# A graph transformer block on one core: order of work and waits in six stages

## The chip, the cores and the metric

The kernel runs on one core of a Trainium2 chip. The metric is device time of one execution in microseconds, the median of several runs. The profile is of one further execution.

## The reference

The input is 1250 nodes with 1024 features and 20,000 edges. After a layernorm, a two-layer graph network (GraphSAGE, mean over neighbours) and a linear-kernel attention with 16 heads of 64 and 256 features run on the same input, and both are added to x; then comes a quantised feed-forward network with a convolution along the nodes.

```python
def sage_layer(h, src, dst, deg_inv, W_self, W_neigh, b):
    agg = segment_sum(h[src], dst, num_segments=h.shape[0])
    return h @ W_self + (agg * deg_inv[:, None]) @ W_neigh + b

# graph network, on xn = layernorm(x)
h = relu(sage_layer(xn, ..., W_self0, W_neigh0, b0))
gnn = sage_layer(h, ..., W_self1, W_neigh1, b1)

# attention
q, k, v = split(xn @ w_qkv, 3)                      # 16 heads
f = lambda x: exp(x @ proj - max(x @ proj))         # 256 features
kv, k_sum = f(k).T @ v, sum(f(k))
mix = (f(q) @ kv / (f(q) @ k_sum + 1e-6)) @ w_out + b_out

x = x + gnn + mix
# feed-forward: rows to int8 range, weights to -1, 0, 1, conv of 3 nodes, silu
h = silu(conv1d(bit_linear(layernorm(x), w1)))
out = x + bit_linear(h, w2)
```

## The kernel before

All engines run programs of their own, written out by hand, with semaphores between them. The work is cut into 10 tiles of 125 nodes (`NT`), 8 chunks of 128 features (`KC`), and panels of 256 columns (`PW`). Exact float products are made of three passes: each operand is split into a high and a low part, ScalarE (ACT) casts the high part, VectorE (DVE) or GpSimd (POOL) subtracts for the low part, and TensorE (PE) does high x high, high x low and low x high (lines 144 to 146). So before each product stands a chain: landing, cast, subtraction.

The stages follow one another in `program`:

- `stage_nodes`: layernorm of the tiles, turning them (`turned_rest`, `turned_top`) for the products, the values V (`keep_v`), and from the edge list (`sources`) the adjacency, built window by window (`window`, `odd`).
- `stage_sage0`: the first graph layer. Per 128 columns f of the output PE makes own products s = W_self x, the neighbours' products p, and the aggregation n over the adjacency. `split_ws` splits the own weights, `keep_p` stores and splits the neighbours' products, `sum_totals` and `step` compute the step of the ternary weights of the feed-forward network; PE sums the totals over partitions with one small matmul.
- `stage_attention`: eight pairs of heads. `project` makes z of the features, `add_kv` adds a tile's keys times values, `turn_q` turns a tile of query features, `multiply` makes the output of two tiles, `some` makes the next pair's q and k between these. POOL splits the features of k (`att_k_hi`, `att_k_lo`) and the output (`split_att`). After the last pair's queries PE makes the first 6 (`FILL`) of the 10 tiles of p = h W_neigh1 of the second layer; nothing of the next pair stands between the last queries. The panel `wn` of these weights is split on ACT and DVE.
- `stage_sage1`: the second graph layer, four panels j. In each, PE makes the rest of the p tiles, then for t = 0 to 9 the own product s(t) (24 matmuls) and the aggregation a(t) over the adjacency (20 matmuls); DVE adds both and the x tile into `mid`. The adjacency comes back from DRAM in five pairs of tiles by POOL's queue, tile t needs pair t // 2. SP issues, in this order, the own weights, the biases, two x tiles, then `load_next` (both next weight panels, 1 MB each), then per tile t the store of `mid` and the x tile t + 2.
- `stage_tail`: output projection, layernorm, and the quantised feed-forward network in five groups g of 250 nodes; per tile DVE does `add`, `norm`, `codes_of`, `codes2`; `scale_h` scales the hidden values of a group, `convolve` and silu follow, and PE needs the scaled values to free its banks for the next product.

The lines that the change touches at its centre are these of the second layer's POOL and SP programs:

```python
for i in range(PAIRS):
    if i == BIAS_AFTER:
        pool.wait_ge(bias_in, 32)
        nc.gpsimd.tensor_tensor(bias[:, :], bias[:, :], bias2[:, :], ALU.add).then_inc(bias_ready, 1)
    spread_dma(pool, adj[:, i, :, :].bitcast(F32), adj_dram[:, :, 2 * i * M:2 * (i + 1) * M], adj_in[i])
```

## Time and profile before

| | |
|---|---|
| median of 3 runs | 1503.41 us (1502.73 to 1504.62) |
| profiled execution, own time | 1512.12 us |
| its span, first to last instruction | 1510.3 us |
| mean granted clock of TensorE | 0.986 |
| busy: PE, DVE, ACT, POOL | 1429.1 (95%), 738.3 (49%), 604.2 (40%), 310.6 (21%) us |
| DMA | 140.39 MB, mean 93 GB/s |

Busy time is time in which an instruction of that engine ran. With PE at 95%, what other engines do counts only where PE waits for it. The profiled execution is one run of the program, with its own time; the parts of its span are what the rows below show. A granted clock of 1.00 is 2.4 GHz, one of 0.50 is 1.2 GHz, and a window with another value mixes both.

### The profile page before, as it was taken

The page shows a single profiled execution, that of the slowest core. Times are in us where ns is not written, and L with a number is a line of the kernel's source. Part 1 is how long each engine was busy: PE and PEld are TensorE (multiplying, and loading weights), DVE is VectorE, ACT ScalarE, POOL GpSimd, SP SyncE. Part 2 cuts the span into 40 slices and gives each one's busy share as a digit, 9 for nine tenths or more (in the row PEclk, how much of TensorE's full clock was granted, in tenths as well). Part 3 has the DMA queues.
Part 4 walks back from the last instruction along what each step waited for, and adds up shares of the span by engine and source line. Part 5 has one row for each costly group of instructions (what it writes and reads, how often), then busy time and mean ns, then how long its engine had stood idle before and what let it go on. Part 6 is the DMA issues. An engine that isn't in the chain of part 4 may idle for free. (4 is left out here: it accounts for less than half of the span.)

```text
span 1510.3 us, 25268 instructions
## 1 busy us (share of the span) xinstructions
PE 1429.1 (95%) x9800; PEld 1352.4 (90%) x9802; DVE 738.3 (49%) x1513; ACT 604.2 (40%) x1333; POOL 310.6 (21%) x349
## 2 busy tenths in 40 slices
PE   6999999999999899999999999877999999998996
PEld 5799999999999899999999998777999999876774
DVE  7677233131412365765765766512131223367677
ACT  3378312121322366766766766410111111214444
POOL 2011000000000337447447446220000000000012
PEclk9999999999999999999999999898999999999999
DMA  9241623231323502202202204484121122563323
GB/s 233 39 102 36 209 76 105 70 110 63 119 62 111 152 8 80 66 29 80 66 29 80 63 18 162 172 213 116 54 67 59 59 64 78 146 194 82 83 60 104
DMA packets 138930, 140.39 MB, mean 93 GB/s; under 512 B 41177, under 2 KB 126083, under 8 KB 138446
## 3 DMA queue, kind: packets, MB, share of 16 engines
q1 hardware_dynamic: 133707, 119.93, 27.2%
q0 software_dynamic: 5120, 19.06, 4.6%
q8 instruction: 68, 1.11, 0.3%
q14 instruction: 35, 0.29, 0.1%
HBM read 94.77 MB, written 44.19 MB: 92 GB/s over the span
## 5 line engine op out<-in xcount | busy, mean ns | idle before, releaser
L1304 ACT ACTIVATE att_feat<-att_ps_z,att_neg_max 125x256 f32<-125x256 f32 x320 | 132.4, 480 | 115.4 <-DVE att_neg_max L1424 59.5
L1424 DVE TENSOR_REDUCE att_neg_max<-att_ps_z 125x2 f32<-125x512 f32 x160 | 103.2, 683 | 57.0 <-PE att_ps_z L1547 56.2
L1251 POOL TENSOR_TENSOR att_k_lo<-att_feat,att_k_hi 125x512 fp32r<-125x512 f32 x80 | 108.1, 1372 | 3.2
L144 PE MATMUL sage_ps_s<-late_ws_hi,turned_hi 128*125 128x256 f32 x320 | 92.2, 288 | 12.4 <-DVE sage_mid L1841 12.1
L1794 ACT ACTIVATE sage_mean<-sage_ps_a,all_inv_col 125x256 f32<-125x256 f32 x40 | 19.0, 475 | 200.6 <-PE sage_ps_a L1882 200.6
L1880 PE MATMUL sage_ps_a<-late_p,late_adj 125*125 125x256 f32 x400 | 97.0, 282 | 1.9 <-DMA late_adj<-adj_dram 1.9
L1882 PE MATMUL sage_ps_a<-late_p,late_adj 125*125 125x256 f32 x400 | 96.7, 281 | 0.0
L144 PE MATMUL sage_ps_p<-graph_wide_hi,turned_hi 128*125 128x256 f32 x320 | 90.1, 281 | 4.1 <-DVE sage_p_lo L917 2.0
L145 PE MATMUL sage_ps_s<-late_ws_lo,turned_hi 128*125 128x256 f32 x320 | 91.7, 286 | 0.0
L146 PE MATMUL sage_ps_s<-late_ws_hi,turned_lo 128*125 128x256 f32 x320 | 91.6, 286 | 0.0
L145 PE MATMUL sage_ps_p<-graph_wide_lo,turned_hi 128*125 128x256 f32 x320 | 89.8, 281 | 0.0
L146 PE MATMUL sage_ps_p<-graph_wide_hi,turned_lo 128*125 128x256 f32 x320 | 89.7, 280 | 0.0
L1057 PE MATMUL sage_ps_n<-graph_adj,sage_p_lo 125*128 125x418 f32 (+1 forms) x240 | 84.5, 352 | 0.0
L1055 PE MATMUL sage_ps_n<-graph_adj,sage_p_hi 125*128 125x418 f32 (+1 forms) x240 | 84.4, 352 | 0.0
L1237 POOL CAST att_v_hi<-att_raw_v 125x1280 fp32r<-125x1280 f32 x8 | 10.1, 1262 | 357.9 <-DMA att_raw_v<-v 347.3
L1836 DVE TENSOR_TENSOR sage_mean<-sage_mean,sage_x_in 125x256 f32<-125x256 f32 x40 | 17.0, 426 | 129.3 <-ACT sage_mean L1794 129.2
L144 PE MATMUL sage_ps_p<-late_wn_hi,turned_hi 128*125 128x256 f32 x272 | 76.5, 281 | 1.6 <-DVEq L1854 1.6
L1880 PEld LDWEIGHTS sage_ps_a<-late_p,late_adj 125*125 125x125 f32 x400 | 74.7, 187 | 2.1 <-issue 2.1
L145 PE MATMUL sage_ps_p<-late_wn_lo,turned_hi 128*125 128x256 f32 x272 | 76.2, 280 | 0.0
L146 PE MATMUL sage_ps_p<-late_wn_hi,turned_lo 128*125 128x256 f32 x272 | 76.2, 280 | 0.0
L1882 PEld LDWEIGHTS sage_ps_a<-late_p,late_adj 125*125 125x125 f32 x400 | 74.6, 187 | 0.0
L144 PEld LDWEIGHTS sage_ps_s<-late_ws_hi,turned_hi 128*125 128x125 f32 x320 | 61.4, 192 | 13.0 <-DVE sage_mid L1841 12.5
(328 smaller groups left out, 4543.3 us busy)
## 6 DMA issues: line engine op xcount, KB each, us to landing
sage_raw_f<-in_L_ffn_w SPq DMA_DIRECT2D x16, 512.0 KB, 4.0
adj_dram<-graph_adj SPq DMA_DIRECT2D x1, 5468.8 KB
late_adj<-adj_dram POOLq DMA_DIRECT2D x5, 1093.8 KB, 18.4
att_raw_v<-v SPq DMA_DIRECT2D x8, 625.0 KB
oT_hi<-att_att_hi SPq DMA_DIRECT2D x40, 125.0 KB, 1.7
oT_lo<-att_att_lo SPq DMA_DIRECT2D x40, 125.0 KB, 2.0
sage_x_in<-in_x SPq DMA_DIRECT2D x40, 125.0 KB
mid<-sage_mid SPq DMA_DIRECT2D x40, 125.0 KB
```

Of the source, the lines that this page charges most:

```text
L144: pe.matmul(out, lh, rh, start=first, stop=False)
L145: pe.matmul(out, lh, rl, start=False, stop=False)
L146: last = pe.matmul(out, ll, rh, start=False, stop=final)
L1055: pe.matmul(ps_n[t][:, 0:WIDTH[t]], p_hi[0:M, a, at], adj[0:M, a, cols(t)], start=(a == 0), stop=False)
L1057: last = pe.matmul(ps_n[t][:, 0:WIDTH[t]], p_lo[0:M, a, at], adj[0:M, a, cols(t)], start=False, stop=(a == NT - 1))
L1251: nc.gpsimd.tensor_tensor(k_lo[0:M, t % 2, :], feat[0:M, t % 2, :], k_hi[0:M, t % 2, :].bitcast(F32), ALU.subtract).then_inc(k_ready, 1)
L1304: last = nc.scalar.activation(feat[0:M, t % 2, h * NF:(h + 1) * NF], ps_z[t % 2][0:M, h * NF:(h + 1) * NF], ACT.Exp, bias=neg_max[0:M, t % ...
L1424: nc.vector.tensor_reduce(neg_max[0:M, t % 2, :], ps_z[t % 2][0:M, :].rearrange("p (h f) -> p h f", h=2), AX_X, ALU.max, negate=True).then ...
L1794: nc.scalar.activation(mean[0:M, t % 2, :], ps_a[t % 2][0:M, 0:PW], ACT.Copy, scale=inv_col[0:M, t:t + 1]).then_inc(mean_ready, 1)
L1836: nc.vector.tensor_tensor(mean[0:M, t % 2, :], mean[0:M, t % 2, :], x_in[0:M, t % 2, :], ALU.add).then_inc(sum_ready, 1)
L1880: pe.matmul(ps_a[t % 2][0:M, 0:PW], adj[0:M, t // 2, a, of(t)], p_hi[a], start=(a == 0), stop=False)
L1882: last = pe.matmul(ps_a[t % 2][0:M, 0:PW], adj[0:M, t // 2, a, of(t)], p_lo[a], start=False, stop=(a == NT - 1))
```

## The change

1. `stage_nodes`: on DVE `sources(0)` goes behind `turned_rest(6)`, `moments(6)`, `layernorm(6)`, `turned_rest(7)` and `split_w(1)`. On ACT `turned_top(8)` and `keep_v(7)` go ahead of the first windows, `turned_top(9)` ahead of the third.
2. `stage_sage0`: `split_ws(0)` and `split_ws(1)` go behind `keep_p(4)` and `keep_p(7)`; the step of the ternary weights and PE's small matmul go from f = 4 to f = 3.
3. `add_kv` waits for the high part of k only, does four matmuls, and waits for the low part ahead of the last two; the second `add_kv` of a step goes behind `some("q", ..., False)`.
4. The first three tiles of the second layer go, in halves of 12 matmuls, between the last pair's queries (`EARLY = 3`), with their casts and splits; the split of `wn` goes from s = 2 to s = 1 on DVE.
5. POOL issues the first two adjacency pairs in the attention stage (`ADJ_EARLY = 2`), then in the second layer the sum of the biases, then pair 2; pairs 3 and 4 wait for the aggregation of tiles 0 and 2. SP issues `load_next` at t = 2, behind two stores and two x tiles, in each of the panels.
6. `stage_tail`: for odd t `scale_h(g, 0)` and `scale_h(g, 1)` go ahead of `codes2` and `add(t, 0)`.

```diff
@@ stage_nodes, DVE
-            sources(0)
             turned_rest(6)
             moments(6)
             layernorm(6)
             turned_rest(7)
             split_w(1)
+            sources(0)
@@ stage_nodes, ACT
+            turned_top(8)
+            keep_v(7)
             act.wait_ge(iota_ready, 2)
             for w in range(AHEAD):
+                if w == AHEAD - 1:
+                    turned_top(9)
                 odd(w)
                 odd_hot(w)
-            turned_top(8)
-            keep_v(7)
-            turned_top(9)
@@ stage_sage0, ACT and DVE (each: no split_ws ahead of the loop)
+        WS_AFTER = (4, 7)
                     for n in range(f // 2 * NT, (f // 2 + 1) * NT):
                         keep_p(n)
+                        if n in WS_AFTER:
+                            split_ws(WS_AFTER.index(n))
@@ stage_sage0, DVE
-                if f == 4:
-                    step()
                 if f == 3:
                     sum_totals()
+                    step()
@@ stage_sage0, PE, from the head of f == 4 to behind the own products of f == 3
+                if f == 3:
+                    pe.wait_ge(total_ready, 1)
+                    pe.wait_ge(p_ready, 2 * NT)
+                    nc.tensor.matmul(ps_p[1][:, 300:302], ones_r[:, :].bitcast(F32), total[:, :],
+                                     start=True, stop=True).then_inc(total_summed, 1)
@@ stage_attention, add_kv
-                pe.wait_ge(k_ready, hp * NT + (t + 3))
-                for h in range(2):
-                    at = slice(h * NF, (h + 1) * NF)
-                    for n, (l, r) in enumerate(((v_hi, k_hi), (v_lo, k_hi), (v_hi, k_lo))):
+                pe.wait_ge((k_even_ready, k_odd_ready)[t % 2], hp * STEPS + (t // 2 + 1))
+                for n, (l, r) in enumerate(((v_hi, k_hi), (v_lo, k_hi), (v_hi, k_lo))):
+                    if n == 2:
+                        pe.wait_ge(k_ready, hp * NT + (t + 3))
+                    for h in range(2):
+                        at = slice(h * NF, (h + 1) * NF)
@@ stage_attention, PE, the last pair's queries
+            def fill(t, first, end):
+                if first == 0:
+                    if t == 0:
+                        pe.wait_ge(wn_ready, 1)
+                        pe.wait_ge(t_ready["q"], HP * 2 * CT)
+                    pe.wait_ge(h_in[((t + 1) * M - 1) // CW], 32)
+                    if t >= 2:
+                        pe.wait_ge(p_ready, t - 1)
+                out = ps_g[t % 2][0:M, 0:PW]
+                for k in range(first, end):
+                    ...
                         if not last:
                             some("k", hp + 1, s, True)
+                        elif s >= STEPS - EARLY:
+                            fill(s - (STEPS - EARLY), 0, KC // 2)
                     if s == 1:
                         turn_kv(hp)
                     if s >= 2:
                         multiply(hp, s - 2)
                     if not last:
                         some("k", hp + 1, s, False)
+                    elif s >= STEPS - EARLY:
+                        fill(s - (STEPS - EARLY), KC // 2, KC)
@@ stage_attention, POOL
             for s in (2, 3, 4):
                 split_att(HP - 1, s)
+            pool.wait_ge(z_done, HP * 2 * NT)
+            pool.wait_ge(g_done["q"], HP * CT)
+            for i in range(ADJ_EARLY):
+                spread_dma(pool, adj[:, i, :, :].bitcast(F32), adj_dram[:, :, 2 * i * M:2 * (i + 1) * M], adj_in[i])
@@ stage_sage1, SP
-                else:
-                    load_next(j)
                 for t in range(NT):
+                    if not last and t == NEXT_AFTER:
+                        load_next(j)
@@ stage_sage1, POOL
-            for i in range(PAIRS):
-                if i == BIAS_AFTER:
-                    pool.wait_ge(bias_in, 32)
-                    nc.gpsimd.tensor_tensor(bias[:, :], bias[:, :], bias2[:, :], ALU.add).then_inc(bias_ready, 1)
+            pool.wait_ge(bias_in, 32)
+            nc.gpsimd.tensor_tensor(bias[:, :], bias[:, :], bias2[:, :], ALU.add).then_inc(bias_ready, 1)
+            for i in range(ADJ_EARLY, PAIRS):
+                if i > ADJ_EARLY:
+                    pool.wait_ge(agg_done, 2 * (i - ADJ_EARLY) - 1)
@@ stage_tail, DVE
             for t in range(3, NT):
                 if t % 2:
                     g = (t - 3) // 2
+                    scale_h(g, 0)
+                    scale_h(g, 1)
                     if g >= 1:
                         codes2(2 * g - 2)
                     add(t, 0)
-                    hidden(g)
+                    hidden(g, begun=True)
```

Three places as the programs have them. PE in the last pair's queries, at a step s with s >= 2: before, the turn of the query features (`att_ps_t`) is followed by `multiply` (`att_ps_o`).

```order
L1547 MATMUL att_ps_z<-att_pj_lo,att_qT_6414 125x256
L1574 MATMUL att_ps_t<-all_ident,att_feat 128x125 x8
L144 MATMUL att_ps_o<-att_qf_hi,att_kv_hi 128x250
L145 MATMUL att_ps_o<-att_qf_lo,att_kv_hi 128x250
L146 MATMUL att_ps_o<-att_qf_hi,att_kv_lo 128x250
L144 MATMUL att_ps_o<-att_qf_hi,att_kv_hi 128x250
```

In the change the first 12 matmuls of a tile of the second layer (`att_ps_g` of `late_wn`) stand there, `multiply` behind them, and 12 more behind that.

```order
L1560 MATMUL att_ps_z<-att_pj_lo,att_qT_6414 125x256
L1588 MATMUL att_ps_t<-all_ident,att_feat 128x125 x8
L1624 MATMUL att_ps_g<-late_wn_hi,turned_hi 125x256
L1625 MATMUL att_ps_g<-late_wn_lo,turned_hi 125x256
L1626 MATMUL att_ps_g<-late_wn_hi,turned_lo 125x256
L1624 MATMUL att_ps_g<-late_wn_hi,turned_hi 125x256
```

What moved: six halves of 12 matmuls from behind the last `multiply` to both sides of `multiply` in steps 2 to 4.

POOL at the end of attention, before: the last output's split, the change of stage, three pairs of the adjacency, the sum of the biases.

```order
L1231 TENSOR_TENSOR att_att_lo<-att_att,att_att_hi 128x250
L1080 UNCONDITIONAL_BRANCH
L1765 UNCONDITIONAL_BRANCH
L120 DMA late_adj<-adj_dram 112x10x250
L121 DMA late_adj<-adj_dram 13x10x250
L120 DMA late_adj<-adj_dram 112x10x250
L121 DMA late_adj<-adj_dram 13x10x250
L120 DMA late_adj<-adj_dram 112x10x250
L121 DMA late_adj<-adj_dram 13x10x250
L1771 TENSOR_TENSOR sage_bias<-sage_bias,sage_bias_13640 128x1024
```

And in the change:

```order
L1236 TENSOR_TENSOR att_att_lo<-att_att,att_att_hi 128x250
L120 DMA late_adj<-adj_dram 112x10x250
L121 DMA late_adj<-adj_dram 13x10x250
L120 DMA late_adj<-adj_dram 112x10x250
L121 DMA late_adj<-adj_dram 13x10x250
L1084 UNCONDITIONAL_BRANCH
L1795 UNCONDITIONAL_BRANCH
L1799 TENSOR_TENSOR sage_bias<-sage_bias,sage_bias_13726 128x1024
L120 DMA late_adj<-adj_dram 112x10x250
```

What moved: two pairs ahead of the change of stage (the branches), and the sum of the biases ahead of the third pair. SP in the first panel, before:

```order
L1759 ISA
L1711 ISA
L1711 DMA later_next_raw<-in_L_gnn_W_neigh 128x8x256
L1711 DMA late_raw_s<-in_L_gnn_W_self 128x8x256
L1752 ISA
L1753 ISA
L1753 DMA mid<-sage_mid 125x256
```

And in the change, one store and one x tile further on:

```order
L1783 ISA
L1783 DMA mid<-sage_mid 125x256
L1749 ISA
L1749 DMA sage_x_in<-in_x 125x256
L1759 REGISTER_ALU
L1741 ISA
L1741 DMA later_next_raw<-in_L_gnn_W_neigh 128x8x256
L1741 DMA late_raw_s<-in_L_gnn_W_self 128x8x256
```

What moved: the two panels of weights behind two stores and two x tiles.

DVE in the tail, group g = 1 to 3, before: the code of a tile (L2363), the two steps of `codes2`, the first half of `add`, then the scaling of the hidden values.

```order
L2363 TENSOR_SCALAR tail_code<-tail_y 125x1024
L2399 TENSOR_SCALAR tail_y_15757<-tail_y_15757 125x512
L2402 TENSOR_SCALAR tail_code_15758<-tail_y_15757 125x512
L2336 TENSOR_TENSOR tail_x_15747<-tail_ps_x,tail_x_15747 125x512
L2339 BN_STATS tail_stats<-tail_x_15747 125x6
L2370 TENSOR_TENSOR tail_h<-tail_ps_h,tail_step_row 128x250 x2
```

And in the change:

```order
L2394 TENSOR_SCALAR tail_code<-tail_y 125x1024
L2401 TENSOR_TENSOR tail_h<-tail_ps_h,tail_step_row 128x250 x2
L2431 TENSOR_SCALAR tail_y_15843<-tail_y_15843 125x512
L2434 TENSOR_SCALAR tail_code_15844<-tail_y_15843 125x512
L2367 TENSOR_TENSOR tail_x_15833<-tail_ps_x,tail_x_15833 125x512
L2370 BN_STATS tail_stats<-tail_x_15833 125x6
```

What moved: the scaling, ahead of `codes2` and `add`.

## Rows read from the trace of the kernel before

**Rows 1.** Waits of PE over the span: for whom, us, times, longest.
```profile
PE sage_ps_s L144 <- DVE sage_mid L1841: 12.1, 2, 7.5
PE tail_ps_h L2088 <- DVE tail_h L2370: 10.9, 4, 3.0
...
PE att_ps_z L1546 <- ACT att_feat L1304: 5.1, 7, 1.0
...
PE att_ps_kv L1556 <- POOL att_k_lo L1251: 3.4, 11, 0.3
```

**Rows 2.** Timeline of the first stage (start, us, operation, idle before, releaser).
```profile
54.96 0.19 DVE L436 CAST nodes_s_f<-nodes_edges 128x60 f32<-128x60 int32 x1 [5.98 <-DMA nodes_edges<-in_edges]
...
57.70 0.68 DVE L383 TENSOR_TENSOR turned_lo<-nodes_bank,turned_hi 128x500 fp32r<-128x500 f32 x1
...
59.02 0.50 PE L680 MATMUL nodes_ps_v<-graph_wide_hi,turned_hi 128*125 128x512 f32 x1 [2.29 <-DVE turned_lo L383]
```

**Rows 3.** Windows: length, busy of PE, PEld, DVE, ACT, POOL, clock, DMA, GB/s.
```profile
59.00:64.00 5.00, 4.98 (x17) 3.94 (x18) 4.52 (x14) 0.20 (x1) 0.00 (x0) 0.66 0.25 50
960.00:965.00 5.00, 3.31 (x16) 3.05 (x16) 3.35 (x3) 1.48 (x4) 2.53 (x5) 0.50 0.15 51
1020.00:1030.00 10.00, 8.22 (x44) 8.02 (x44) 0.06 (x1) 0.47 (x1) 0.00 (x0) 0.68 1.00 238
1050.00:1060.00 10.00, 10.00 (x87) 10.00 (x86) 1.96 (x6) 0.95 (x2) 0.00 (x0) 1.00 0.18 52
1425.07:1427.32 2.25, 0.17 (x2) 0.00 (x0) 2.15 (x4) 0.58 (x2) 0.00 (x0) 1.00 0.00 0
1428.00:1433.00 5.00, 5.00 (x25) 4.02 (x24) 4.52 (x12) 3.46 (x8) 0.00 (x0) 0.66 0.02 3
```

**Rows 4.** Timeline of the first layer, PE and DVE.
```profile
173.13 0.38 PE L144 MATMUL sage_ps_p<-graph_wide_hi,turned_hi 128*125 128x256 f32 x1 [1.98 <-DVE sage_p_lo L917]
...
320.45 0.35 PE L1055 MATMUL sage_ps_n<-graph_adj,sage_p_hi 125*128 125x418 f32 x1
...
321.81 0.16 DVE L927 TENSOR_REDUCE sage_total<-sage_totals 128x2 f32<-128x8 f32 x1 [7.96 <-ACT sage_tern L868]
...
336.51 0.35 PE L144 MATMUL sage_ps_p<-graph_wide_hi,turned_hi 128*125 128x256 f32 x1 [1.44 <-DVE sage_scale L932]
```

**Rows 5.** Timeline of DVE in the last queries.
```profile
946.50 2.28 DVE L1491 TENSOR_TENSOR late_wn_lo<-later_next_raw,late_wn_hi 128x2048 fp32r<-128x2048 f32 x1
```

**Rows 6.** Timeline of POOL around the end of attention.
```profile
985.62 0.95 POOL L120 DMA_DIRECT2D late_adj<-adj_dram  x1 [10.21 <-POOLq L1080]
...
1002.12 2.38 POOL L1771 TENSOR_TENSOR sage_bias<-sage_bias,sage_bias 128x1024 f32<-128x1024 f32 x1 [11.95 <-DMA sage_bias<-in_L_mix_b_out]
```

**Rows 7.** Timeline of the second layer's first panel: ACT, PE, SP.
```profile
993.17 1.91 ACT L1779 CAST late_ws_hi<-late_raw_s 128x2048 fp32r<-128x2048 f32 x1 [1.24 <-DMA late_raw_s<-in_L_gnn_W_self]
...
997.47 0.38 PE L144 MATMUL sage_ps_s<-late_ws_hi,turned_hi 128*125 128x256 f32 x1 [0.28 <-DVE late_ws_lo L1816]
...
1010.34 0.48 ACT L1794 ACTIVATE sage_mean<-sage_ps_a,all_inv_col 125x256 f32<-125x256 f32 x1 [4.69 <-PE sage_ps_a L1882]
...
1020.11 0.57 PE L144 MATMUL sage_ps_s<-late_ws_hi,turned_hi 128*125 128x256 f32 x1 [4.60 <-DVE sage_mid L1841]
...
1035.83 0.58 PE L144 MATMUL sage_ps_s<-late_ws_hi,turned_hi 128*125 128x256 f32 x1 [7.50 <-DVE sage_mid L1841]
...
1048.18 0.28 PE L144 MATMUL sage_ps_s<-late_ws_hi,turned_hi 128*125 128x256 f32 x1
...
1009.84 14.67 SPq L1753 DMA_DIRECT2D mid<-sage_mid  x1
```

**Rows 8.** DMA queues from 1004 to 1020 us: packets, MB, share of 16 engines.
```profile
q0 software_dynamic: 637, 2.69, 80.9%
q1 hardware_dynamic: 639, 0.64, 23.5%
```

**Rows 9.** The page's DMA issues: KB each, median us to landing.
```profile
late_raw_s<-in_L_gnn_W_self SPq DMA_DIRECT2D x4, 1024.0 KB, 6.6
```

More of the change, by code:

```diff
@@ L881, in ffn_piece @@
                 act.sem_inc(f_seen, 1)
-            split_ws(0)
             for f in range(NF_PAN):
@@ L1029, in _ @@
             for f in range(NF_PAN):
-                if f == 4:
-                    pe.wait_ge(total_ready, 1)
-                    pe.wait_ge(p_ready, 2 * NT)
-                    nc.tensor.matmul(ps_p[1][:, 300:302], ones_r[:, :].bitcast(F32), total[:, :],
-                                     start=True, stop=True).then_inc(total_summed, 1)
                 if f % 2 == 0:
@@ L1114, in stage_attention @@
         raw_in = {n: m.sem(f"raw_{n}_in") for n in "qkvp"}
+        adj_in = [m.sem(f"adj_in{i}") for i in range(ADJ_EARLY)]
         h_in = [m.sem(f"h_in{c}") for c in range(CT)]
@@ L1402, in _ @@
             keep_turned(HP - 1, NT - 1)
+            keep_p(EARLY - 1)
             keep_out(HP - 1, 3)
-            keep_p(0)
             keep_out(HP - 1, 4)
-            for t in range(1, FILL):
+            for t in range(EARLY, FILL):
                 keep_p(t)
@@ L1513, in _ @@
             invert(HP - 1, 2)
+            keep_p(EARLY - 1)
             invert(HP - 1, 3)
-            keep_p(0)
             invert(HP - 1, 4)
-            for t in range(1, FILL):
+            for t in range(EARLY, FILL):
                 keep_p(t)
@@ L1597, in some @@
                     gemm(n, hp, a + 3, b - a - 3)
+            def fill(t, first, end):
[8 more added lines that the diff above has]
+                for k in range(first, end):
+                    pe.matmul(out, xT_hi[:, k, tile(t)], wn_hi[:, k, :], start=(k == 0), stop=False)
+                    pe.matmul(out, xT_hi[:, k, tile(t)], wn_lo[:, k, :], start=False, stop=False)
+                    last = pe.matmul(out, xT_lo[:, k, tile(t)], wn_hi[:, k, :], start=False, stop=(k == KC - 1))
+                if end == KC:
+                    last.then_inc(p_done, 1)
             def pair(hp, last=False):
@@ L1613, in pair @@
                         add_kv(hp, 2 * s - 2)
+                    some("q", hp, s, False)
+                    if s:
                         add_kv(hp, 2 * s - 1)
-                    some("q", hp, s, False)
                     if hp and s < 2:
@@ L1649, in _ @@
             multiply(HP - 1, 4)
-            pe.wait_ge(wn_ready, 1)
-            pe.wait_ge(t_ready["q"], HP * 2 * CT)
-            for t in range(FILL):
-                pe.wait_ge(h_in[((t + 1) * M - 1) // CW], 32)
-                if t >= 2:
-                    pe.wait_ge(p_ready, t - 1)
-                exact_product(pe, ps_g[t % 2][0:M, 0:PW],
-                              [(xT_hi[:, k, tile(t)], xT_lo[:, k, tile(t)], wn_hi[:, k, :], wn_lo[:, k, :])
-                               for k in range(KC)]).then_inc(p_done, 1)
-        return m, m.hand_over([att_out])[0]
+            for t in range(EARLY, FILL):
+                fill(t, 0, KC)
+        return m, m.hand_over([att_out])[0], m.hand_over(adj_in)
 def stage_sage1(nc, space, before, w_neigh, w_self, b_graph, b_out, x, w_out, hT_hi, hT_lo, inv_col, mid_dram, raw, w_hi, w_lo, adj,
-                adj_dram, att_out, p_parts, oT_hi_dram, oT_lo_dram, out_parts, out_raw, o_first):
+                adj_dram, att_out, adj_in, p_parts, oT_hi_dram, oT_lo_dram, out_parts, out_raw, o_first):
     with ExitStack() as stack:
@@ L1678, in stage_sage1 @@
         m.take([att_out])
-        adj_in = [m.sem(f"adj_in{i}") for i in range(PAIRS)]
+        m.take(adj_in)
+        adj_in = adj_in + [m.sem(f"adj_in{i}") for i in range(ADJ_EARLY, PAIRS)]
         raw_in = {n: m.sem(f"raw_{n}_in") for n in "ns"}
```

40 lines of the change are left out of this document (23 added, 17 removed).

## The prediction

> **What bounds the kernel now.** The table of busy times gives TensorE (PE) 95% of the span, and the chain of work that ended last is mostly its products. So what can be gained is time in which PE stands idle, or runs at the lower of its two clock levels (1.2 and 2.4 GHz; a granted clock of 0.50 is the lower). I read PE's waits first [rows 1]: behind two waits for `sage_mid` of 12.1 us stand four for `tail_h` of 10.9, seven for `att_feat` of 5.1 and eleven for `att_k_lo` of 3.4. The difference between one PE start and the next, less the usual pitch, sums to 78 us over all stages, my estimate from the timeline; the change touches about 50 of it. Then I read the timeline at each place, and the windows for the clock there [rows 3]: a stretch after a wait is often at 0.50 for some microseconds, so a wait costs more than its own length. A row of undisturbed work, 87 matmuls of 256 columns in 10.00 us [rows 3], gives the pitch used below, 0.115 us.
>
> **The sum, part by part.** All of it is against the profiled execution (1512.12, span 1510.3), which stands 8.7 above the median of the runs (1503.41); I take the same difference off the median.
>
> *A, first stage.* DVE sits 5.98 us until the edge list lands, then does the chain of small casts from 54.96 to 57.70 (2.74), and only then `turned_lo`, for which PE waits 2.29 [rows 2]. With sources(0) behind the turning, the inputs of `turned_lo` are there before PE's product ends. That takes out the 2.29 and the slow stretch behind it: 5 us at 0.66 mean clock with 17 matmuls [rows 3], about 3.4 us at the half level, so 1.6. A = 3.9 (2.3 to 4.2). The moved chain lies on DVE beside long products; the window work that needs it starts over 10 us later. ScalarE's two moved steps have that slack too, so I put them at nothing; without it they cost their own length, about 3 us.
>
> *B, first layer.* The wait of 1.98 at 173.13 is for `sage_p_lo`, queued on DVE behind the split of the own weights [rows 4]. Moved behind the fourth and seventh casts it goes: 2.1 with the late start. The step of the ternary weights moves from the head of f=4, where PE waits 1.44 (336.51), to the end of f=3's own products. There PE turns to the aggregation at 320.45, but the sum of the totals is done only at 321.81 + 0.16 = 321.97 [rows 4]. PE would wait 1.4 to 1.5 there. So this half removes a wait and adds one of the same size: 0. B = 2.1 (0.6 to 3.6).
>
> *C, keys times values.* Today six matmuls wait for `k_lo`. Now four go first, on `k_hi` alone: 4 x 0.115 = 0.46 of cover for waits whose sum is 3.4 in 11 [rows 1], 0.3 each, plus the later place of the second one. Waits of 0.3 go wholly; with the restart lost too, 3.3. POOL makes `k_hi` and `k_lo` one after the other, and where POOL itself is the late one, the wait only moves to the next site. C = 3.3 (0 to 5).
>
> *D, first tiles of the second layer among the last queries.* The same 144 matmuls of the six tiles are issued; 72 of them (8.3 us at the pitch) leave the end and stand between the queries of steps 2 to 4. What they can fill: from the turn of step 2 (about 943.4) to the end of the tiles I count 7.5 us of waits, most of them for `att_feat` [rows 1], and the time at the half level: PE busy 3.31 of 5 at 0.50 in 960 to 965 [rows 3], some 10 us in all, 4.0 of it lost. Together 11.5. What stays: PE needs `wn_lo`, whose split takes 2.28 on DVE [rows 5]. It moves to step 1, begins when DVE's other work there ends at 943.3, and is ready at 945.6, so the first half tile waits 2.2. Then `multiply` of steps 3 and 4 still wait for their reciprocals, 1.5 to 1.9 each. 11.5 - 5.6 = 5.9: the tiles end near 978 instead of 984. D = 5.9 (3 to 7). The lower end is that the half clock does not go.
>
> *E, adjacency paced.* The waits here are the longest. The first own product starts at 997.47, the seventh at 1048.18 [rows 7]: 50.7 for six tiles. Undisturbed a tile takes 5.2 (ScalarE's mean of the second tile, 0.48 behind 4.69 idle [rows 7]), so 31.2. That leaves 19.5, of which 4.60 at 1020.11 and 7.50 at 1035.83 are for `sage_mid` and some 2 for the first pair of the adjacency; most of the rest is clock, 0.68 in 1020 to 1030 [rows 3]. With the wait for `late_ws_lo` ahead, 20.0 is to be had. Why `sage_mid` waits: it is the store of mid that is issued at 1009.84 and is held for 14.67 [rows 7]; SP's queue is full behind 2 MB of the next weights, and both queues move the same number of packets, 637 and 639 in 16 us, but 2.69 MB of POOL's and 0.64 of SP's [rows 8], 40 KB per us. Alone the same 1 MB lands in 6.6 [rows 9].
>  In the change the 2 MB wait until two tiles are stored, and pairs 3 and 4 until tiles are aggregated, so both `sage_mid` waits and their slow clock should go. New is what stands at the stage's head. POOL now issues pairs 0 and 1 right behind its last split, 10.21 before today's 985.62 [rows 6], so at about 975. From issue to first packet I see 4.6 there, hence packets from 980, just when SP asks for the own weights (about 979). 2 x 1.22 MB at POOL's 168 KB per us of [rows 8] take 14 us; till then SP's 1 MB has moved 0.55 MB, and it lands at 994 to 995, not at 987. Today it lands at 993.17 [rows 7], with the stage 6 later. Cast and split take 4.3 (993.17 to 997.47) [rows 7], so `late_ws_lo` is ready at 998 to 999, where PE would want it at 979.6 + 11.4 = 991. **So what D gives is taken back at the first own product**: a stall of 7, and 2.4 of half clock behind it. Bias adds (2.38 [rows 6]) end near 1000, the third pair lands near 1009, wanted at 1021; the fourth and fifth have more. From 998 six tiles of 5.2 each and the slow 2.4 put the seventh at 1031.6, against 1048.18. D + E = 16.5, and 0.5 off for a third x tile that stands behind the 2 MB: 16. By the parts, E alone is 10.1.
>  The rows show equal packets, not equal bytes. The Trainium skill, DMA: Bandwidth & Descriptors, section on queues, rings and completion order, says that each DMA engine goes round the queues with work and drains a whole packet before it switches. This speaks against moving pairs 0 and 1 to where the own weights are loaded, since their large packets take the greater share of bytes; the 637 and 639 agree with it. The sum by it is the one above; without it, with bytes shared equally, the weights would land near 989 and D + E be 22.
>
> *F, tail.* Four times PE waits for `tail_h`, 10.9 in all [rows 1]. The scaling stands on DVE behind four instructions of 2.25 in total (two of the codes, two of add) [rows 3] at g = 1 to 3, and behind the two of add at g = 0. Moved ahead of them: 1.4 at g = 0; 1.2 at g = 1, where ScalarE's next step bounds it to half; 2.25 at g = 2, and the slow stretch of 1428 to 1433, 0.66 mean with 25 matmuls [rows 3], another 1.2; 2.0 at g = 3. F = 8.0 (4 to 9.5). What is now late is the codes and the add, 0.8 each behind; PE asks for them over 3 us after. If not, F loses about half.
>
> Sum: 3.9 + 2.1 + 3.3 + 16 + 8.0 = 33.3. 1512.1 - 33.3 = 1478.8 profiled, **1470 for the median**, 2.2% faster. About 0.2% (3 us) is what a measurement of this kernel can tell from none.
>
> **Rivals.**
> *R1, no stall at the first own product.* If the two early pairs are through before SP's weights begin, or POOL's packets start late enough, D + E is the whole 5.9 + 20.0 = 26 and the time 1460. For it: POOL issues about 4 us before SP. Against: 2.44 MB take at least 7 us even alone. With half of the stall left, 1464. Chance 0.17.
> *R2, gains given back.* The waits move along the list: the x tiles stand behind 2 MB in SP's queue and PE stalls at the seventh tile (up to 4), the half tiles of D wait for `wn_lo` at half clock (D = 3), C and F give half (1.6, 4). 33.3 - 4 - 2.9 - 1.7 - 4 = 20.7, so 1483. For it: nearly every wait in [rows 1] has a second one within 2 us behind it. Chance 0.20.
> *R3, slower.* SP's 2 MB at t=2 are ahead of the x tile for the fifth own product. PE wants it 18.4 us after they are issued. If the queue moves at the contended 0.64 MB in 16 us [rows 8] all through, they take 52 and PE stalls 34 in the first step, with 3.5 of half clock: 33.3 - 37.5 = -4, 1508. It decides at a landing 50 us after the issue. Against: POOL has then one pair at a time and gaps of 10 us between, and in later steps no pair at all. Chance 0.02.
> *R4, that the change does not do what it says:* POOL's wait for all products of the queries may let the pairs start only when the last tiles begin, near 978. Then the weights land at the same time as in the forecast or later by 2, and the time is 1472; it lies in the forecast.
>
> **Numbers.** Forecast 0.60, R1 0.17, R2 0.20, R3 0.02, no change 0.01. Adding the low ends of the parts (A 2.3, B 0.6, C 0, D + E 12, F 4) is 19 and the high ends (4.2, 3.6, 5, 26, 9.5) 48; all at once is unlikely. 8 in 10: 1458 to 1482. Faster by over 0.2%: 0.96; within: 0.02; slower: 0.02.
>
> **What would show it.** A: the first product after 59 starts without a wait and at full clock. B: none at 173, one of 1.4 near 311 to 316 in its place. C: `att_k_lo` nearly gone from PE's waits. D: half tiles between the turns, last tile ends 6 us earlier relative to the queries' begin. E: `sage_mid` gone; in its place `late_ws_lo` with 6 to 8 us; SP's longest store issue under 5. F: `tail_h` down from 10.9 to under 4. I am wrong if the own weights come in time (R1), if a wait for `sage_mid` or `sage_x_in` of over 4 stands in the first panel, or if the later panels, today without a wait, get one.

## The result and the profile after

The changed kernel takes 1489.21 us (median of 4 runs, 1485.16 to 1489.82) beside 1503.15 of the kernel before in the same comparison: ratio 0.990, 95% interval 0.9881 to 0.9919. In a second comparison it was 1486.79 beside 1506.54 (0.9871, 0.9831 to 0.9911). It is about 1% faster; the forecast was 1470 and its range ended at 1482. The profiled execution has its own time 1489.13 and span 1487.3, against 1512.12 and 1510.3.

PE's waits after (for whom, us, times, longest), to be read beside [rows 1]:

```profile
PE sage_ps_p L144 <- DVEq L1885: 15.6, 1, 15.6
...
PE sage_ps_s L144 <- DVE sage_mid L1872: 6.0, 1, 6.0
...
PE att_ps_z L1559 <- ACT att_feat L1313: 3.5, 4, 1.4
...
PE tail_ps_h L2119 <- DVE tail_h L2401: 2.7, 4, 1.6
...
PE att_ps_g L1624 <- DVE late_wn_lo L1504: 2.2, 1, 2.2
...
PE sage_ps_p L1044 <- DVE sage_total L928: 1.3, 1, 1.3
```

The waits for `sage_mid` are down from 12.1 to 6.0 (one of 1.4 in a second profile of the changed kernel) and those for `tail_h` from 10.9 to 2.7, and `att_k_lo` is gone from the list. On top stands a wait that the kernel before had only at its usual length of under 2 us: 15.6 us for the first product of the second layer. Its releaser, DVE's sequencer, is only the last of the five engines to pass. What held all of them is found by asking for the line of the stage change: the last work of each sequencer in the attention stage (count, then ns min/median/max, then start).

```profile
L1084 PEldq DRAIN  x1: 2312/2312/2312, 964.0 to 964.0; - x1
L1084 ACTq DRAIN  x1: 403/403/403, 966.4 to 966.4; - x1
...
L1084 POOLq DRAIN  x1: 14435/14435/14435, 966.7 to 966.7; - x1
```

PE and ACT drain in 2.3 and 0.4 us. GpSimd's drain starts at 966.7 and lasts 14.4 us, to 981.2. Ahead of it stand the issues of the two early pairs (the first and the last of four; start and us):

```profile
965.40 0.95 POOL L120 DMA_DIRECT2D late_adj<-adj_dram  x1
...
967.86 0.59 POOL L121 DMA_DIRECT2D late_adj<-adj_dram  x1
```

And until the drain ends, GpSimd's queue (q0) is moving them (968 to 981 us: packets, MB, share):

```profile
q0 software_dynamic: 560, 2.42, 82.6%
```

That is 2.42 of the 2.50 MB of the two pairs, at 186 KB per us. By the packets' own times the first starts at 967.24, 1.8 us behind the first issue, and the last ends at 979.91, 1.3 ahead of the drain's end. PE's two places in the timeline:

```profile
981.89 0.57 PE L144 MATMUL sage_ps_p<-late_wn_hi,turned_hi 128*125 128x256 f32 x1 [15.59 <-DVEq L1885]
...
1032.46 0.58 PE L144 MATMUL sage_ps_s<-late_ws_hi,turned_hi 128*125 128x256 f32 x1 [6.04 <-DVE sage_mid L1872]
```

The first is the wait at the stage change. The second is the seventh own product, at 1048.18 in [rows 7].

By stage, from the first product of a stage to that of the next (from PE's timeline; the last column of a row is the end of the span):

| | first stage | first layer | attention | second layer | tail | span |
|---|---|---|---|---|---|---|
| before | 165.3 | 330.0 | 490.3 | 327.2 | 197.5 | 1510.3 |
| before, second profile | 160.8 | 330.0 | 488.7 | 327.2 | 201.3 | 1508.1 |
| after | 160.7 | 327.7 | 493.5 | 317.3 | 188.1 | 1487.3 |
| after, second profile | 160.2 | 327.9 | 495.3 | 312.0 | 188.2 | 1483.6 |
| forecast, against the first row | -3.9 | -2.1 | -3.3 -5.9 | -10.1 | -8.0 | -33.3 |
| measured, after against the first row | -4.6 | -2.4 | +3.2 | -9.9 | -9.4 | -23.0 |

The attention stage, in which the wait at its end is counted, is the one that is longer. The table also shows the other error: the first stage of the kernel before lasts 165.3 in the profile that the prediction read and 160.8 in a second one. The changed kernel differs too from one profile to the next, by 5.3 in the second layer.

### The profile page after: what moved, and what is told of

Same layout as the page of the kernel before. It is cut to its first block and busy times, and to the rows that moved or that the text cites. A ratio compares the mean times of both kernels' runs of the same rounds, so it can differ in the third digit from the quotient of the medians.

```text
span 1487.3 us, 25276 instructions
## 1 busy us (share of the span) xinstructions
PE 1418.1 (95%) x9800; PEld 1346.9 (91%) x9802; DVE 739.2 (50%) x1513; ACT 603.7 (41%) x1333; POOL 312.6 (21%) x349
## 5 line engine op out<-in xcount | busy, mean ns | idle before, releaser
L144 PE MATMUL sage_ps_p<-late_wn_hi,turned_hi 128*125 128x256 f32 x272 | 77.4, 285 | 15.6 <-DVEq L1885 15.6
L1242 POOL CAST att_v_hi<-att_raw_v 125x1280 fp32r<-125x1280 f32 x8 | 10.1, 1260 | 350.8 <-DMA att_raw_v<-v 344.5
L1463 DVE RECIPROCAL att_den<-att_den 128x250 f32<-128x250 f32 x40 | 68.4, 1710 | 3.0 <-ACT att_den L1359 2.7
```

Source lines behind the costliest of these rows:

```text
L144: pe.matmul(out, lh, rh, start=first, stop=False)
L1463: nc.vector.reciprocal(den[:, n % 2, :], den[:, n % 2, :]).then_inc(inv_ready, 1)
```

## The experiments

Two families. Kernels with a name in b_ are the kernel before with one part of the change; those with a_ or e_ are the changed kernel, again or with one part altered. Each stage is one block of the program, at whose end every engine drains and all meet. The theory after the result: the end of a block makes GpSimd wait for its own transfers, and the early pairs put 14 us of them there. The rivals: GpSimd is busy for another reason; the pacing or the later load of the weights costs the time.

### The kernel before, again (b_again)

> The kernel before, once more, for a second profile of it. The profiled execution of the kernel before stood 8.7 us above its median. Theory 1: one of its waits in the second layer's first panel (4.60 and 7.50 us for sage_mid) is a matter of chance and shorter in the usual execution: then this profile has a span of 1501 to 1503 and the two waits sum to under 6. Theory 2: the profile itself costs the 8.7: then the span is again about 1510 and the waits are as they were. Time about 1503 in both.

Ratio 0.9999 (0.9973 to 1.0025), and the runs of both spread over 1500 to 1514. Theory 1 fell: the waits for `sage_mid` are even longer here,

```profile
PE sage_ps_s L144 <- DVE sage_mid L1841: 13.7, 2, 9.4
```

and the span is 1508.1. That is what theory 2 expected, but profiling does not cost 8.7 in general: the profiled execution is 3.6 above the median of its runs here, and in b_early and b_tail it is 1.7 and 2.4 below it. What differs between the two profiles is the first stage, in DVE's timeline:

```profile
51.29 0.19 DVE L436 CAST nodes_s_f<-nodes_edges 128x60 f32<-128x60 int32 x1 [2.63 <-DMA nodes_edges<-in_edges]
...
54.04 1.26 DVE L383 TENSOR_TENSOR turned_lo<-nodes_bank,turned_hi 128x500 fp32r<-128x500 f32 x2
```

The edge list comes 3.7 us earlier than in [rows 2] (51.29 for 54.96), so `turned_lo` is done before PE asks, and PE has no wait there and no time at half clock. The tail in turn is 3.8 longer in this profile, with a mean granted clock of 0.95 instead of 0.98. One profile is one draw of these.

### The drain taken away (e_nodrain)

```diff
-        block = stack.enter_context(nc.Block())
+        block = stack.enter_context(nc.Block(no_gpsimd_drain=True))
```

> The changed kernel, with the attention stage's block ended without GpSimd's drain. Theory (the drain waits until the two early adjacency pairs have landed, and every engine waits for it at the change of stage): PE's 15.6 us wait at the stage change falls to about 2, but the own weights are then loaded beside the adjacency, so a wait of 4 to 7 for late_ws_lo comes at the first own product; time 1489 - 14 + 6 + 2 = 1483. Rival (GpSimd is busy making the descriptors and would hold the barrier anyway): the wait at the stage change stays over 12 and the time at 1489.

1481.24, ratio 0.9851 (0.9829 to 0.9873).

```profile
968.76 0.38 PE L144 MATMUL sage_ps_p<-late_wn_hi,turned_hi 128*125 128x256 f32 x1 [1.70 <-DVEq L1885]
...
990.90 0.57 PE L144 MATMUL sage_ps_s<-late_ws_hi,turned_hi 128*125 128x256 f32 x1 [10.53 <-DVE late_ws_lo L1847]
```

The stage change is back at its usual wait, 13 us earlier, and the first own product waits 10.53 for `late_ws_lo`, where 4 to 7 was expected: this is the stall that the prediction had put there (7). The rival is out: GpSimd was held by nothing but the drain. By the medians, of different comparisons, the time is 6 to 8 lower than the changed kernel's; the rest of the 14 is lost in the new place.

### One early pair (e_one)

```diff
-ADJ_EARLY = 2
+ADJ_EARLY = 1
```

> The changed kernel with one early pair of the adjacency instead of two. Theory (the drain lasts as long as the early transfers): the drain of 14.4 us falls to 7 to 9 and PE's wait at the stage change from 15.6 to 8 to 10, time about 1482. Rival (a fixed cost of a drain behind any transfer of GpSimd): the drain stays at 12 or more, time 1487 to 1489.

```profile
L1084 POOLq DRAIN  x1: 9524/9524/9524, 966.4 to 966.4; - x1
```

9.5 us for 1.25 MB and 14.4 for 2.50: the drain grows with the transfer. It ends 0.6 behind the last packet here (975.32), 1.3 in the changed kernel and 0.9 in b_early, so it follows the transfer and is not a fixed cost. The wait at the stage change was 9.6, as expected. The time did not follow: 1487.83, where 1482 was expected. A wait of 13.4 for `sage_mid` came up in the first panel, where four pairs were now left to load.

### The pairs back at the head of the second layer (e_late)

```diff
@@ stage_attention, POOL
-            pool.wait_ge(z_done, HP * 2 * NT)
-            pool.wait_ge(g_done["q"], HP * CT)
-            for i in range(ADJ_EARLY):
-                spread_dma(pool, adj[:, i, :, :].bitcast(F32), ...)
@@ stage_sage1, POOL
+            for i in range(ADJ_EARLY):
+                spread_dma(pool, adj[:, i, :, :].bitcast(F32), ...)
             pool.wait_ge(bias_in, 32)
```

> The changed kernel, with pairs 0 and 1 of the adjacency issued at the head of the second layer (as before), ahead of the sum of the biases; the rest of the change stays. Theory (drain): the wait at the stage change is about 2 instead of 15.6, the first own product waits under 1, the first aggregation 0 to 2, time 1489 - 14 + 1 = 1476. Rival (pacing and the late load of the next weights cost time by themselves): the first panel loses 5 or more somewhere else and the time is over 1481.

1479.18, ratio 0.9835 (0.9814 to 0.9857).

```profile
970.10 0.39 PE L144 MATMUL sage_ps_p<-late_wn_hi,turned_hi 128*125 128x256 f32 x1 [1.61 <-DVEq L1884]
...
988.33 0.35 PE L1910 MATMUL sage_ps_a<-late_p,late_adj 125*125 125x256 f32 x1 [2.51 <-DMA late_adj<-adj_dram]
...
1023.91 0.58 PE L144 MATMUL sage_ps_s<-late_ws_hi,turned_hi 128*125 128x256 f32 x1 [5.42 <-DVE sage_mid L1871]
```

No drain (the stage change at 970.10), a wait of 2.51 for the first pair, and 5.42 at the seventh tile. By the medians the change is 8 to 10 us better without the early issue than with it. The attention stage is 13 to 15 shorter (480.2), the second layer 4 to 9 longer (321.1). So the drain is what costs most. The rival is half right: the 5.42 are a loss of over 5 elsewhere in the first panel, as it said, but the time stays under its 1481.

### The early issue alone (b_early)

The diff is the one of the change for GpSimd in the attention stage, on the kernel before; pairs 2 to 4 and the weights stay as they were.

> The kernel before, with one part of the change alone: adjacency pairs 0 and 1 issued by GpSimd behind its last split in the attention stage. In the kernel before that split ends 8.5 us ahead of the last tile, so the 14.4 us drain is partly covered. Theory (drain): the second layer starts at 14.4 - 8.5 = 6 later than in the kernel before; the first aggregation's 2 us wait goes, and the waits for sage_mid shrink by 3 to 6 since fewer bytes are in the way: time -2 to +4 against before. Rival (early pairs are free, PE's tiles hide them): the stage change is where it was and the time 5 to 8 lower.

1499.27, ratio 0.9967 (0.9944 to 0.999): 5 us faster, where -2 to +4 was expected.

```profile
L1082 POOLq DRAIN  x1: 14307/14307/14307, 971.0 to 971.0; - x1
...
985.99 0.58 PE L144 MATMUL sage_ps_p<-late_wn_hi,turned_hi 128*125 128x256 f32 x1 [7.76 <-DVEq L1862]
...
1023.63 0.38 PE L144 MATMUL sage_ps_s<-late_ws_hi,turned_hi 128*125 128x256 f32 x1 [2.60 <-DVE sage_mid L1849]
```

The drain is the same 14.3 us, but here it starts 7.3 ahead of the last tile's end (978.3, where PE's own drain ends), so it makes PE wait 7.76, 6.2 more than usual. That was expected. Not expected was the other side: the second layer is 312.8 instead of 327.2, one wait of 2.60 in place of two of 12.1. So the early pairs do what they are for; the price is the drain, and it depends on how long after GpSimd PE comes to the end.

### The early tiles taken out (e_nofill)

```diff
-EARLY = 3
+EARLY = 0
```

> The changed kernel, with all six tiles of the second layer behind the last queries, as before (EARLY = 0; the split of wn stays at step 1). Theory (GpSimd's drain ends the stage, so what PE gains by the early tiles only lengthens its wait): the last tile ends 6 later, PE's wait at the stage change falls from 15.6 to about 9, and the time stays within 2 of the changed kernel. Rival (the early tiles bring their 6 us to the time): 1494 to 1496.

1482.70, ratio 0.9848 (0.9808 to 0.9888), beside 0.9871 (0.9831 to 0.9911) of the changed kernel in the same comparison (a_again).

```profile
979.73 0.57 PE L144 MATMUL sage_ps_p<-late_wn_hi,turned_hi 128*125 128x256 f32 x1 [7.75 <-DVEq L1883]
```

The wait at the stage change halves, 7.75 for 15.6, and the time is no longer than with the early tiles; by the medians it is 4 us shorter, with intervals that overlap. What part D gained was lost to the drain wholly. More than that: with the early tiles GpSimd's first issue comes 2.2 to 3.9 later, counted from the first product of the attention stage, since its last split waits for `multiply`, which the tiles push back. The drain ends as much later, and the stage lasts 493.5 and 495.3 in the two profiles with them, 491.4 without.

### add_kv alone (b_kv) and the tail alone (b_tail)

> The kernel before, with the new add_kv alone. Theory: PE's eleven waits for att_k_lo (3.4 us, 4.9 with restarts) go, and the time from the attention stage's first product to the second layer's is 486 instead of 488.7 to 490.3 (3 to 4.5 less). Rival (GpSimd is the late one, waits move to att_feat): under 1.5 less.

```profile
PE att_ps_z L1546 <- ACT att_feat L1304: 6.1, 7, 1.4
...
PE att_ps_kv L1557 <- POOL att_k_lo L1251: 0.8, 1, 0.8
```

1505.83, ratio 1.0005 (0.9984 to 1.0026). `att_k_lo` falls from 3.4 to 0.8 and `att_feat` rises from 5.1 to 6.1. The time of this comparison shows no gain, and its interval leaves room for one of 2.4 us at most. The whole stage, 486.7 beside 488.7 and 490.3, says little, as the next run has 484.2 without part C. A cleaner measure is the stage from its first product to the last pair's last product of keys and values, ahead of what part D moves: 436.6 here, 434.6 to 436.6 in the ten profiles with the new `add_kv` (here and in the changed kernel's variants), 438.9 to 441.3 in the four without.

> The kernel before, with the scaling ahead of codes2 and add in the tail alone. Theory: the four waits for tail_h (10.9 us) fall to under 3 and the tail lasts 188 instead of 197.5 (one profile) or 201.3 (the other), of which 8 is the waits and the rest time at half clock behind them. Rival (half of it comes back as waits for codes and add): 192 to 194.

```profile
PE tail_ps_h L2088 <- DVE tail_h L2370: 2.7, 4, 1.6
```

1496.05, ratio 0.9942 (0.9924 to 0.996): 9.4 us. The tail lasts 188.4, beside 197.5 and 201.3. In the same profile the attention stage was 484.2 with no line of it changed: PE stayed at full clock among the last queries, where the profiles of before had 10 us at 0.50. The 10 us that the prediction counted in part D are partly chance too.

### The weights' load split (e_latesplit)

```diff
@@ on e_late, stage_sage1, SP
-        NEXT_AFTER = 2
+        NEXT_AFTER = (2, 7)
-                    if not last and t == NEXT_AFTER:
-                        load_next(j)
+                    if not last and t in NEXT_AFTER:
+                        load_next(j, "ns"[NEXT_AFTER.index(t)])
```

> The changed kernel with pairs 0 and 1 at the head of the second layer (as in e_late), and the own weights of the next panel loaded at t = 7 instead of t = 2. Theory (the 5.59 us wait for sage_mid at the seventh tile of e_late is the x tile standing behind 2 MB in SP's queue): with 1 MB ahead of it the wait is under 1 and its half clock goes; time 1479 - 8 = 1471. Rival (the x tile is late because of GpSimd's pairs 3 and 4): the wait stays over 4.

1478.38, ratio 0.982 (0.9793 to 0.9847): no gain on e_late that can be told. The wait moved to another tile: the seventh own product has none, and the fifth waits 9.44, for the x tile of t = 2.

```profile
1013.02 0.58 PE L144 MATMUL sage_ps_s<-late_ws_hi,turned_hi 128*125 128x256 f32 x1 [9.44 <-DVE sage_mid L1870]
```

That tile is issued at 992.52, ahead of any of the next weights (997.23), and is used at 1011.63, so here the rival was right:

```profile
1011.63 0.43 DVE L1861 TENSOR_TENSOR sage_x_in<-sage_x_in,sage_bias 125x256 f32<-125x256 f32 x1 [16.96 <-DMA sage_x_in<-in_x]
```

and the queues show why (992 to 999 us: packets, MB, share):

```profile
q0 software_dynamic: 337, 1.50, 102.4%
q1 hardware_dynamic: 17, 0.02, 0.9%
```

GpSimd's queue 337 packets, SP's 17, while SP has two stores and two x tiles waiting.

### The adjacency on SP's queue (e_sp, e_sp2)

```diff
@@ e_sp: stage_attention, SP
-            for s in (2, 3, 4):
+            for s in (2, 3):
                 store(HP - 1, s)
+            sp.wait_ge(z_done, HP * 2 * NT)
+            sp.wait_ge(g_done["q"], HP * CT)
+            for i in range(ADJ_EARLY):
+                spread_dma(sp, adj[:, i, :, :].bitcast(F32), ...)
+            store(HP - 1, 4)
@@ e_sp: stage_sage1, SP, behind the first x tiles
+            sp.wait_ge(att_out, 32 * HP * STEPS + 32)
+            for i in range(ADJ_EARLY, PAIRS):
+                spread_dma(sp, adj[:, i, :, :].bitcast(F32), ...)
```

In e_sp `ADJ_EARLY` is 1. In e_sp2 SP issues pair 1 at the place of the last loop, pairs 2, 3 and 4 at t = 1, 3 and 5 of the first panel, and the next weights at t = 2 and 7.

> The changed kernel, with the whole adjacency on SP's queue instead of GpSimd's: pair 0 at the end of attention ahead of the last store, pairs 1 to 4 in the second layer behind the own weights, the biases and two x tiles. Theory (GpSimd's drain and the starving of SP's small transfers by GpSimd's large packets are what is left in the first panel): no long drain, stage change about 2, the first panel's waits sum to under 4 (late_ws_lo 1 to 2), x tiles land within 8 us unless behind the pairs; time 1479 - 12 = 1467. Rival (it is the volume: 6 MB of adjacency, 2 MB of weights and the x tiles need the time whatever the queue): waits of over 8 in the first panel and 1476 or more.

1476.99, ratio 0.9815 (0.9776 to 0.9854): the rival's time. GpSimd's drain is back at

```profile
L1084 POOLq DRAIN  x1: 841/841/841, 963.6 to 963.6; - x1
```

but the x tile stands behind the pairs:

```profile
1007.70 0.58 PE L144 MATMUL sage_ps_s<-late_ws_hi,turned_hi 128*125 128x256 f32 x1 [7.72 <-DVE sage_mid L1872]
```

> As e_sp, but SP issues in the order of need in the first panel: pair 1 ahead of the tiles, pair 2 at t = 1, next neighbour weights at t = 2, pairs 3 and 4 at t = 3 and 5, next own weights at t = 7. Theory (the 7.88 us wait of e_sp is a small x tile standing behind 3.7 MB of adjacency in the one queue): no wait for sage_mid over 1 in the first panel and no half clock behind it, second layer 308 to 310 instead of 317.8, time 1477 - 9 = 1468. Rival (the register-free first panel or the order of DMAs adds its own waits): 1474 to 1477.

1466.74, ratio 0.9755 (0.974 to 0.9771): 37 us faster than the kernel before and some 20 faster than the changed one. The volume is the same as in e_sp, so it was the order that cost the time there. In the whole second layer two waits are left on PE:

```profile
969.13 0.39 PE L144 MATMUL sage_ps_p<-late_wn_hi,turned_hi 128*125 128x256 f32 x1 [1.61 <-DVEq L1888]
...
981.20 0.38 PE L144 MATMUL sage_ps_s<-late_ws_hi,turned_hi 128*125 128x256 f32 x1 [0.48 <-DVE late_ws_lo L1850]
```

The layer lasts 308.0, as expected. This is the version that beats both.

### The changed kernel, again (a_again)

> The changed kernel, once more, beside the kernel before on the same chip. Theory (the first stage's wait and some half-clock stretches of the kernel before are chance, the changed kernel has fewer places for them): runs of the changed kernel stay within 5 us of each other, those of before spread over 10 or more; median 1487 to 1490. Rival (both spread alike): the changed kernel spreads over 10 too.

1482.91 to 1489.19, ratio 0.9871 (0.9831 to 0.9911), beside 1501.7 to 1509.8 of the kernel before. The changed kernel spreads over 6 us, a little more than expected, and the kernel before over 8. In its profile the wait at the stage change is again 15.6, and the one for `sage_mid` is 1.4 instead of 6.0.

## Why the prediction was wrong

Its direction was right; the size was not. Against the profiled execution it said 33.3 and 23.0 came; for the median it said 33.4 and 14 came (20 in the second comparison). Two steps failed.

**The first: part E, in the sentence "What D gives is taken back at the first own product".** The prediction had the early pairs meet the own weights in the DMA queues, and it put the change of stage itself at nothing. They never met: GpSimd did not leave the attention stage until its pairs had landed, and every engine waited with it, 15.6 us where 1.6 is usual. That is the missing term, 14.0. The forecast had the second layer's first product at 979.6 on the time scale of the kernel before; less the 9.3 of A, B and C that is 970.3, and it came at 981.89. That is 11.6 late; at the first own product, forecast 988.7 (998 less 9.3), it was 995.1. The wait for `late_ws_lo` that was forecast did not come there, because the weights started only behind the drain. It came in e_nodrain, once the drain was gone, with 10.53 instead of 7. By stages, attention and the second layer together were to give 19.3 and gave 6.7; the other three gave 2.3 more than forecast. The difference, 10.3, is the whole miss against the profiled execution. That the second layer alone gave 9.9, as forecast, is luck: the stall of 9.4 (7 and 2.4) at the first own product did not come, and the wait of 6.0 at the seventh, with its half clock, did.

A smaller term of the same step was misread as well. The 4.6 from GpSimd's issue to its first packets came with a backlog of SP's queue and did not come without one: from 986 to 990, in the kernel before, the only queue of data that moves is SP's,

```profile
q1 hardware_dynamic: 1023, 1.14, 86.5%
```

and the first packets come 4.8 to 5.2 behind the issue in before, b_again and e_late. Issued early, ahead of SP's loads, they come 1.8 to 1.9 behind it, in after, a_again, e_one and e_nodrain alike. The pairs are 1.25 MB each and not 1.22, which is 0.4 us in that sum.

The price was in the trace of the kernel before, and the prediction did not ask for it. Its first stage ends with a store of V by GpSimd (160.21, landed 162.42), and the line of that stage's end shows

```profile
L157 POOLq DRAIN  x1: 3551/3551/3551, 160.2 to 160.2; - x1
...
L157 PEldq DRAIN  x1: 657/657/657, 163.9 to 163.9; - x1
```

3.6 us for one store of 125 x 512 floats (256 KB); the drain ends 1.3 behind the landing. At the end of attention [rows 6], 10.21 before the first issue "<-POOLq", the same line stood with nothing behind it to drain, 0.84 us. The rule to read from this: what GpSimd has in flight when a block ends belongs to the block. It does not hold for SP: in e_sp2 SP issues the early pair at 964.00, and its drain is

```profile
L1084 SPq DRAIN  x1: 7/7/7, 967.9 to 967.9; - x1
```

while its queue moves 0.50 MB from 967.9 to 970, and the wait at the stage change is the usual 1.61. For GpSimd too it stays open how far the rule holds, since one row speaks against it. At the end of the second layer the drain took

```profile
L1668 POOLq DRAIN  x1: 55/55/55, 1008.3 to 1008.3; - x1
```

with a pair still under way (issued 1006.8, landed 1030.9). There GpSimd had first cleared its semaphores, which has drains of its own (the longest ends at 1007.56, with the pair under way too); which of the two forms waits, and why this one did not, was not tried.

**The second: "I take the same difference off the median".** The profiled execution of before stood 8.7 above its median, and the sum took all of A's 3.9 and all the half clock that this one execution had. b_again shows the first stage 4.5 shorter without any change, because the edge list landed 3.7 earlier, and b_tail an attention stage without its half clock. The changed kernel's profile stands at its own median (1489.13 and 1489.21). So a part of the difference between profile and median should have been taken as a part of the gain already counted: for part A 4.6 came in this pair of profiles and 2.4 on the average of all. This step is 9 of the 19 us by which the median was missed. Not all of the 9 is its fault: the medians of the kernel before in the later comparisons are 1504.15 to 1506.54, so 1503.41 was a low one, and how much of the 9 that is stays open.

All profiles together give the parts a better price than one pair does. Kernels without a part beside kernels with it, means of four to ten profiles each:

| part | forecast | without | with | difference |
|---|---|---|---|---|
| A, first stage | 3.9 | 162.93 | 160.57 | 2.36 |
| B, first layer | 2.1 | 330.31 | 327.95 | 2.36 |
| C, attention up to the last product of keys and values | 3.3 | 439.76 | 436.13 | 3.63 |
| D, from there to the last product of the stage | 5.9 | 46.63 | 42.50 | 4.13 |
| F, tail | 8.0 | 198.21 | 188.19 | 10.02 |

The scatter is widest for D (43.6 to 48.5 without, 40.7 to 43.9 with). These five sum to 22.5 against a forecast of 23.2. What is short is part E: forecast 10.1, and measured 9.9 to 15.2 in the second layer, less the 14.0 of the drain.

Point by point:

- **A**: forecast 3.9, measured 4.6 against the first profile and 0.1 against the second. Five profiles with the old order have 160.8 to 165.3, nine with the new 160.2 to 161.4. The mechanism was right, the value was that of one draw.
- **B**: forecast 2.1, measured 2.4. The wait at 173 is gone, and the step's wait has moved to `sage_total` with 1.3, as forecast (1.4 to 1.5).
- **C**: forecast 3.3; 3.6 by the profiles, not resolved by the time of b_kv.
- **D**: forecast 5.9. The last product of the stage ends 4.1 earlier, counted from the last product of keys and values, and PE waits 2.2 for `late_wn_lo` as written. In the time it gave nothing (e_nofill): the cover it took off was that of the drain.
- **E**: the waits for `sage_mid` fell by 6.1 and one remains, forecast as none or half a microsecond. The cause forecast as R2, an x tile behind 2 MB, was half of it: the timeline of SP shows the full queue (4.05 and 5.45 us to issue),

```profile
1002.10 0.29 SPq L1783 DMA_DIRECT2D mid<-sage_mid  x1
1002.57 0.28 SPq L1749 DMA_DIRECT2D sage_x_in<-in_x  x1
...
1008.74 4.05 SPq L1741 DMA_DIRECT2D late_raw_s<-in_L_gnn_W_self  x1
1015.17 5.45 SPq L1783 DMA_DIRECT2D mid<-sage_mid  x1
1020.82 3.23 SPq L1749 DMA_DIRECT2D sage_x_in<-in_x  x1
```

and DVE waits for the x tile issued at 1020.82 until

```profile
1031.06 0.42 DVE L1863 TENSOR_TENSOR sage_x_in<-sage_x_in,sage_bias 125x256 f32<-125x256 f32 x1 [12.86 <-DMA sage_x_in<-in_x]
```

In e_latesplit, with half of the weights ahead, the fifth tile holds up nobody on PE; there the third is late, behind GpSimd's pairs. In the second profile of the changed kernel the wait is 1.4, so its size is a matter of chance too.
- **F**: forecast 8.0, measured 9.4 twice (after, and b_tail alone by its median). Waits 10.9 to 2.7; in their place PE's waits for the turned codes (`tail_codeT`, ahead of `tail_ps_t`) rise by 0.9.
- **R1 and R3** did not happen; the two pairs alone in the queues took 12.7 us from first to last packet, where R1 had at least 7. **R2**'s time, 1483, was nearest. Its stall at the seventh tile came, its gains given back did not, and what made the time was another cause: no rival priced the end of the stage, and that is where the range was too narrow. R4 had GpSimd's new wait as the one that matters, and it had long been met.

The Trainium skill, DMA: Bandwidth & Descriptors, section on queues, rings and completion order, has each DMA engine go round its queues packet by packet. That agrees with 637 and 639 [rows 8], where both queues have a backlog. Where only one of the queues has a backlog the rows are others, as the last section shows.

## What to carry to other kernels

Before a transfer is moved ahead of a barrier, ask the profile what the engine that issues it does at the barrier, and how long its last transfers take to land; GpSimd's drain here lasted until 0.6 to 1.4 us behind the last packet, and SP's did not wait. Take a gain from one profile only after a second profile shows the same wait, and do not carry a profile's distance from the median through the sum. When a queue feeds small tiles that someone waits for, put the large loads on the same queue in the order of need: that gave 1466.74 here, beside 1476.99 on the same queue out of order, 1479.18 on GpSimd's queue behind the stage change and 1487 to 1489 on it ahead of the change.

## What the runs showed of the hardware

While GpSimd's queue has a backlog, a new transfer of SP's queue gets next to none of the packets for some 5 us. In the changed kernel a store and an x tile are issued at 1002.10 and 1002.57; from 1002 to 1008:

```profile
q0 software_dynamic: 276, 1.19, 102.4%
q1 hardware_dynamic: 1, 0.00, 0.1%
```

276 packets against 1, where 637 against 639 stood once both had a backlog [rows 8]. The same in e_latesplit (337 and 17). An x tile of 125 KB so reached its user only 19 us behind its issue there. The other way round it is the same: GpSimd's first packets come 4.8 us behind the issue when SP's queue is full, 1.8 when it is not. Why the turns begin only after some microseconds was not settled.
